# Attention and feed-forward block: new order of the work, mixed keys in two ways, first and last pair done differently

## What was changed

For the second sequence of each pair, ScalarE stores the transposed input a second time, scaled by 1 - mu_k (`xm1`); VectorE makes the mix `xk1` of it, and TensorE multiplies that once with the unscaled transposed key weights. In the first pair six of the score products go to GpSimd, which reads a copy of the queries made with one more matmul and one more ScalarE copy for each sequence. In the last pair VectorE's additional value products read PSUM and not the ScalarE copy, and its last norm and residual are VectorE's, with only the power on GpSimd. The order of the steps of all engines is new: among other things each slot's score sums are all done in the slot before. Below, the VectorE order is shown; those of TensorE, ScalarE and GpSimd change alike.

```diff
         def value_direct(par, s, n):
 
-            w = WINDOWS.index((n, OFFS[n] // NJ))
-            return nc.vector.tensor_tensor(
-                pv[s][:, n, :, :].rearrange("p j (h d) -> p j h d", d=DH),
-                sc_ps[:, w, :].rearrange("p (j s h) -> p j s h", s=2, h=H)[:, :, s, :].unsqueeze(3)
-                .broadcast_to([P, NJ, H, DH]),
-                v_sb[par][s][:, :].rearrange("p (j h d) -> p j h d", h=H, d=DH), ALU.mult)
-
-        def value_single(eng, par, s, n):
-
             for js, blocks, jt, w in value_pieces(n):
-                last = eng.tensor_tensor(
+                done = nc.vector.tensor_tensor(
+                    pv[s][:, n, js:js + blocks, :].rearrange("p j (h d) -> p j h d", d=DH),
+                    sc_ps[:, w, :].rearrange("p (j s h) -> p j s h", s=2, h=H)[:, jt:jt + blocks, s, :].unsqueeze(3)
+                    .broadcast_to([P, blocks, H, DH]),
+                    v_sb[par][s][:, js * C:(js + blocks) * C].rearrange("p (j h d) -> p j h d", h=H, d=DH), ALU.mult)
+            return done
+
+        def value_single(par, s, n):
+
+            for js, blocks, jt, w in value_pieces(n):
+                last = nc.gpsimd.tensor_tensor(
                     pv[s][:, n, js:js + blocks, :].rearrange("p j (h d) -> p (j h) d", d=DH),
                     probT[s][:, w, jt * H:(jt + blocks) * H].unsqueeze(2).broadcast_to([P, blocks * H, DH]),
                     v_sb[par][s][:, js * C:(js + blocks) * C].rearrange("p (m d) -> p m d", d=DH),
@@ -274,7 +282,7 @@
...
+                first_score_products(0, 2)
+                first_score_products(1, 1)
...
+            def first_score_products(s, chunk):
+
+                pool.wait_ge(q_kept, s + 1)
+                pool.wait_ge(k_ready, nth(first, s))
+                for n in QK_CHUNKS[chunk]:
+                    a = OFFS[n] // NJ
+                    last = nc.gpsimd.tensor_tensor(qk[s][:, n, :, a:P], attT[s][:, :, a:P], k_sb[s][:, :, 0:P - a], ALU.mult)
+                last.then_inc(qk_pool, 1)
 
...
+            def last_scale4(s):
+
+                pool.wait_ge(mv_ready["ln4"], nth(eighth, s))
+                scale("ln4", nth(eighth, s), slice(s, s + 1), mv["ln4"][:, s:s + 1, :, 1], eps4_col).then_inc(coef_ready["ln4"], 1)
...
-            def score_products(pair, s, chunk):
+            def score_products(pair, s, chunk, steps=1):
 
                 dve.wait_ge(q_done, nth(pair, s))
                 dve.wait_ge(k_ready, nth(pair, s))
+                source = at_ps[0] if pair is first and s else q_ps
                 for n in QK_CHUNKS[chunk]:
...
             def value_products_moved(s, n):
 
-                dve.wait_ge(probT_ready, nth(eighth, s))
-                value_single(nc.vector, 1, s, PV_POOL[n]).then_inc(pv_dve[s], 1)
+                dve.wait_ge(probT_ready, nth(eighth, 1))
+                value_direct(1, s, PV_POOL[n]).then_inc(pv_dve[s], 1)
+
+            def mix(pair):
+
+                dve.wait_ge(xm_ready, pairs(pair))
+                dve.wait_ge(xe_ready, nth(pair, 1))
+
+                for p0, blocks, before_col in ((0, 1, 2 + P * (NJ - 1)), (1, 1, 1), (2, NJ - 2, 2 + P)):
+                    last = nc.vector.scalar_tensor_tensor(
+                        xk1[:, P * p0:P * (p0 + blocks)], xe[1][:, 2 + P * p0:2 + P * (p0 + blocks)], mu_col[:, 1:2],
+                        xm1[:, before_col:before_col + P * blocks], ALU.mult, ALU.add)
+                last.then_inc(xk_ready, 1)
 
...
+            def last_subtract_mean(s):
+
+                dve.wait_ge(mv_ready["ln4"], nth(eighth, s))
+                dve.wait_ge(out_ready, nth(seventh, s))
+                for j in range(NJ):
+                    last = nc.vector.tensor_scalar(un[s][:, j, :], u[s][:, j, :], mv["ln4"][:, s, j, 0:1], None, ALU.subtract)
+                last.then_inc(un_last, 1)
+
+            def last_residual2(s):
+
+                dve.wait_ge(un_last, s + 1)
+                dve.wait_ge(coef_ready["ln4"], nth(eighth, s))
+                dve.wait_ge(out_free[1], 16 * (PAIRS // 2))
+                for j in range(NJ):
+                    last = nc.vector.scalar_tensor_tensor(o_sb[1][:, s, j, :], un[s][:, j, :], rstd["ln4"][:, s, j:j + 1],
+                                                          x1[1][s][:, j, :], ALU.mult, ALU.add)
+                last.then_inc(out_last, 1)
 
...
             def slot(f, b, c):
+                score_products(b, 0, 2)
                 score_products(b, 0, 0)
-                score_products(b, 0, 1)
-                score_products(b, 0, 2)
                 statistics_x(f, 0)
-                score_products(b, 1, 1)
                 residual1(c, 0)
                 score_products(b, 1, 2)
                 score_products(b, 1, 0)
+                score_products(b, 1, 1)
                 residual1(c, 1)
                 subtract_max(b, 0)
                 subtract_max(b, 1)
@@ -636,47 +687,54 @@
                 invert_sum(b, 1)
                 statistics_x(f, 1)
                 gate(c, 0)
+                mix(c)
+                value_products(b, 0, 1)
                 value_products(b, 0, 0)
-                value_products(b, 1, 0)
-                value_products(b, 0, 1)
                 value_products(b, 1, 1)
                 statistics_u(c, 0)
+                value_products(b, 1, 0)
                 gate(c, 1)
                 statistics_u(c, 1)
+                score_products(f, 0, 1)
 
...
-                gate(seventh, 0)
+                mix(seventh)
                 value_products(eighth, 0, 1)
-                value_products(eighth, 1, 0)
+                value_products_moved(0, 4)
                 value_products_moved(0, 3)
-                value_products_moved(0, 4)
                 value_products_moved(0, 5)
                 value_products(eighth, 0, 0)
+                value_products_moved(1, 4)
                 value_products_moved(1, 5)
+                gate(seventh, 0)
+                statistics_u(seventh, 0)
+                value_products(eighth, 1, 0)
+                value_products_moved(1, 3)
                 value_products(eighth, 1, 1)
-                statistics_u(seventh, 0)
-                value_products_moved(1, 3)
-                value_products_moved(1, 4)
                 residual1(eighth, 0)
                 gate(seventh, 1)
+                statistics_u(seventh, 1)
                 residual1(eighth, 1)
-                statistics_u(seventh, 1)
                 gate(eighth, 0)
+                mix(eighth)
                 statistics_u(eighth, 0)
+                last_subtract_mean(0)
+                last_residual2(0)
                 gate(eighth, 1)
                 statistics_u(eighth, 1)
+                last_subtract_mean(1)
+                last_residual2(1)
...
+            def keep_queries(s):
+
+                act.wait_ge(q_copied, s + 1)
+                nc.scalar.activation(attT[s][:, :, :], ff_ps[:, :, :], ACT.Identity, bias=b_col[:, 0:1]).then_inc(q_kept, 1)
...
+            def scaled_x1(pair):
+
+                act.wait_ge(xn2T_ps, nth(pair, 1))
+                nc.scalar.activation(xm1[:, 2:2 + T], at_ps[1][:, :, :].rearrange("p j t -> p (j t)"), ACT.Copy,
+                                     scale=one_minus_mu[:, 1:2]).then_inc(xm_ready, 1)
...
+            def copy_queries(s):
+                if s:
+                    pe.wait_ge(q_kept, 1)
+                nc.tensor.matmul(ff_ps[:, :, :], w_qkv[:, 0:C], xnT[s][:, :, :], start=True, stop=True).then_inc(q_copied, 1)
+
...
             def scores(pair, s, chunk, rank, final=False):
 
                 offsets = slice(QK_CHUNKS[chunk][0], QK_CHUNKS[chunk][-1] + 1)
-                pe.wait_ge(qk_ready[s], count(pair, len(QK_CHUNKS), rank))
+                if rank:
+                    pe.wait_ge(qk_ready[s], count(pair, len(QK_CHUNKS), rank))
+                else:
+                    pe.wait_ge(qk_pool, s + 1)
...
             def ffn_keys(pair, s):
+                if s:
+                    pe.wait_ge(xk_ready, pairs(pair))
+                    nc.tensor.matmul(ff_ps[:, :, :], wk_t[:, :], xk1[:, :], start=True, stop=True).then_inc(kk_ps, 1)
+                    return
                 pe.wait_ge(xe_ready, nth(pair, s))
                 nc.tensor.matmul(ff_ps[:, :, :], wk_cur[:, :], xe[s][:, 2:2 + T], start=True, stop=False)
...
+                pe.wait_ge(th_ready, nth(eighth, 0))
+                ffn_gate(eighth, 1)
                 pe.wait_ge(u_ready, nth(eighth, 0))
                 ffn_keys(eighth, 1)
-                pe.wait_ge(th_ready, nth(eighth, 0))
-                ffn_gate(eighth, 1)
+                keep_clock(free, 5)
                 ffn_values(eighth, 1)
 
             schedule(pe, begin, slot, end)
```

More of the change, by code:

```diff
@@ L276, in _ @@
             for s in range(2):
-                sp.wait_ge(out_ready, nth((last, 1), s))
+                sp.wait_ge(out_last, s + 1)
                 sp.dma_start(out_v[PAIRS - 1, :, s, :], o_sb[1][:, s, :, :].rearrange("p j c -> p (j c)"))\
```

(163 more changed lines are left out.)

182 lines of the change are left out of this document (88 added, 94 removed).

## What the kernel has to compute

```python
def _L0_attn_ref(x, W_qkv, b_qkv, W_proj, b_proj):
    q, k, v = split_heads(x @ W_qkv + b_qkv)
    attn = jnp.einsum('bhtd,bhsd->bhts', q, k) * scale
    # fenwick_mask, cut to its causal part: token i sees i, i-1, i-2, i-4, ..., i-256
    attn = jnp.where(mask[None, None], attn, -jnp.inf)
    attn = jax.nn.softmax(attn, axis=-1)
    out = merge_heads(jnp.einsum('bhts,bhsd->bhtd', attn, v))
    return out @ W_proj + b_proj

def _L0_ffn_ref(x, W_r, W_k, W_v, mu_r, mu_k):
    x_prev = jnp.concatenate([jnp.zeros((B, 1, C), x.dtype), x[:, :-1, :]], axis=1)
    xr = mu_r * x + (1.0 - mu_r) * x_prev
    xk = mu_k * x + (1.0 - mu_k) * x_prev
    r = jax.nn.sigmoid(jnp.einsum('btc,dc->btd', xr, W_r))
    k_act = jnp.square(jax.nn.relu(jnp.einsum('btc,dc->btd', xk, W_k)))
    return r * jnp.einsum('btc,dc->btd', k_act, W_v)

x = x + _layernorm(_L0_attn_ref(_layernorm(x), W_qkv, b_qkv, W_proj, b_proj))
x = x + _layernorm(_L0_ffn_ref(_layernorm(x), W_r, W_k, W_v, mu_r, mu_k))
```

## The kernel as it stood

| | |
|---|---|
| median of three runs | 322.27 us |
| profiled execution: time, span | 324.12 us, 322.3 us |
| TensorE busy | 296.7 us, 92% |
| VectorE busy | 268.4 us, 83% |
| GpSimd busy | 222.5 us, 69% |
| ScalarE busy | 215.4 us, 67% |
| score products, VectorE (L568) | 192 operations, mean 610 ns |
| residual of a 128x128 block, VectorE (L608) | 64 operations, mean 344 ns |
| power of four columns, GpSimd (L321) | 23 operations, mean 1199 ns |
| chain that ended last, by engine | PE 56%, ACT 19%, DVE 14%, POOL 4% |

### Profiler output for the unedited kernel

One profiled execution on the slowest core, in us unless ns is written; L12 is line 12 of the kernel. 1 busy time (PEld: TensorE's weight loads), 2 busy tenths in 40 slices (PEclk: granted clock), 3 DMA queues, 4 the chain that ended last, 5 costly groups with the idle time before them and its releaser, 6 DMA issues.

```text
span 322.3 us, 6704 instructions
## 1 busy us (share of the span) xinstructions
PE 296.7 (92%) x2265; PEld 233.3 (72%) x2265; DVE 268.4 (83%) x709; ACT 215.4 (67%) x607; POOL 222.5 (69%) x329
## 2 busy tenths in 40 slices
PE   7899999999999999899999999999989998969870
PEld 7467885688758885778668875888577866969760
DVE  5899999979997999799997999799979898792240
ACT  1322635886788587868787678858786879218882
POOL 6103695499858996699659975899669965645535
PEclk9999999999999999999999999999999999979996
DMA  6210012000310030101210031001010101000011
GB/s 175 87 67 0 3 66 67 1 2 0 132 65 2 2 111 21 65 0 65 65 65 0 0 130 65 0 0 65 3 63 0 65 0 67 0 0 2 1 68 66
DMA packets 7219, 13.35 MB, mean 41 GB/s; under 512 B 1312, under 2 KB 2080, under 8 KB 7200
## 3 DMA queue, kind: packets, MB, share of 16 engines
q1 hardware_dynamic: 5216, 8.85, 7.8%
q10 hardware_dynamic: 1984, 4.26, 3.6%
HBM read 4.72 MB, written 4.19 MB: 28 GB/s over the span
## 4 chain that ended last, share of the span: by engine, by line
PE 56%; ACT 19%; DVE 14%; POOL 4%; issue 3%; DVEq 2%; DMA 1%; POOLq 0%; ACTq 0%
PE at_ps L946 19%; PE sc_ps L930 10%; DVE pv L224 7%; ACT xn L784 4%; PE xk_ps L912 4%; ACT xn L703 4%; PE q_ps L917 4%; PE at_ps L971 4%; PE at_ps L977 3%; ACT prob L737 3%; PE xk_ps L922 3%; PE ff_ps L998 2%; DVEq L540 2%; DVE pv L233 2%; ACT kact L763 2%
## 5 line engine op out<-in xcount | busy, mean ns | idle before, releaser
L568 DVE SCALAR_TENSOR_TENSOR qk<-q_ps,b_col,k_sb 128x384 f32<-128x384 f32 (+5 forms) x192 | 102.9, 610 | 4.4 <-PE q_ps L917 4.1
L233 POOL TENSOR_TENSOR pv<-probT,v_sb 128x512 f32<-128x512 f32 (+3 forms) x118 | 99.1, 875 | 7.5 <-ACT probT L741 7.5
L946 PEld LDWEIGHTS at_ps<-ident,pv 128*128 128x128 f32 x640 | 73.2, 143 | 16.7 <-issue 8.5
L946 PE MATMUL at_ps<-ident,pv 128*128 128x128 f32 x640 | 79.6, 277 | 3.2 <-DVE pv L224 2.7
L376 POOL TENSOR_TENSOR ln_rstd<-ln_var,minus_half 128x4 f32<-128x4 f32 x16 | 16.2, 1015 | 37.2 <-ACT xn L784 37.2
L224 DVE TENSOR_TENSOR pv<-sc_ps,v_sb 128x512 f32<-128x512 f32 x64 | 39.1, 682 | 0.7 <-PE sc_ps L939 0.7
L930 PE MATMUL sc_ps<-qk,head_sum 128*32 128x512 f32 (+1 forms) x384 | 38.3, 526 | 0.1
L768 ACT ACTIVATE attT<-at_ps,b_col 128x512 f32<-128x512 f32 x16 | 11.0, 689 | 29.8 <-PE at_ps L946 29.5
L616 DVE SCALAR_TENSOR_TENSOR u<-th,ff_ps 128x512 f32<-128x512 f32 x16 | 11.0, 686 | 22.5 <-ACT th L757 15.6
L983 PE MATMUL xk_ps<-wr_cur,xe 128*128 128x128 f32 x128 | 25.4, 280 | 3.8 <-ACT v_sb L732 3.8
L321 POOL TENSOR_TENSOR ln_rstd<-ln_veps,minus_half 128x4 f32<-128x4 f32 (+1 forms) x23 | 27.6, 1199 | 1.8
(11 more groups left out here) (102 smaller groups left out, 588.9 us busy)
## 6 DMA issues: line engine op xcount, KB each, us to landing
x_sb<-in_L_attn_x SPq DMA_DIRECT2D x16, 256.0 KB, 2.8
x_res<-x_sb ACTq DMA_DIRECT2D x8, 512.0 KB, 2.9
out<-o_sb SPq DMA_DIRECT2D x7, 512.0 KB, 2.8
out<-o_sb SPq DMA_DIRECT2D x2, 256.0 KB, 2.0
w_qkv<-in_L_attn_W_qkv SPq DMA_DIRECT2D x1, 192.0 KB, 3.9
w_proj<-in_L_attn_W_proj SPq DMA_DIRECT2D x1, 64.0 KB, 5.5
bp_all<-in_L_attn_b_proj ACTq DMA_DIRECT2D x1, 64.0 KB, 5.6
w_ffn<-in_L_ffn_W_r SPq DMA_DIRECT2D x1, 64.0 KB, 4.4
```

The lines of the kernel that those rows point to most:

```text
L233: last = eng.tensor_tensor(pv[s][:, n, js:js + blocks, :].rearrange("p j (h d) -> p (j h) d", d=DH), probT[s][:, w, jt * H:(jt + blocks) * ...
L568: last = nc.vector.scalar_tensor_tensor(qk[s][:, n, jt, pt], q_ps[:, jt, pt], b_col[:, 0:1], k_sb[s][:, js, ps], ALU.add, ALU.mult)
L946: done = nc.tensor.matmul(at_ps[s][:, jt, :], pv[s][:, m, js, :], ident2[:, P - a:2 * P - a], start=opens and jt == 0, stop=closes and jt ...
```

## Measured

New time over old: 0.969, so faster.

The new kernel takes 313.41 us (median; 313.38 to 313.47) beside 323.19 us for the kernel before (322.26 to 325.26): a ratio of 0.969, 95% interval 0.965 to 0.974, so it is about 3% faster. Over all sets the kernel before takes 322.3 to 322.5 us, 323.8 to 324.1 or about 325.2, with a mean granted clock of 0.992, 0.987 and 0.978, so part of the 9.8 us is TensorE's clock, and beside the 322.3 us the gain is 8.9. The profiled execution took 313.47 us, its span is 311.7 us.

The account below looks back on a forecast made before the run. TensorE's own work was taken to set the steady pace, VectorE to limit the first 27 us. Terms: 322.3 - 5 - 3 - 2 - 1.7 = 310.6, called 311 us; range 306 to 316.5 us.

Parts of the forecast that it names:

- the four terms: Savings summed over the whole kernel: loop 5 us, beginning 3 us, last pair 2 us, very end 1.7 us.
- the beginning: Up to 27 us: six VectorE score products, 0.61 us each on the mean, go to GpSimd, saving 3 us.
- the last pair: TensorE waits for value products; six from PSUM cost VectorE about 5 us for 8, less the mix: 2 us saved.
- The loop: Steady pairs: three key matmuls dropped, 0.89 us of TensorE; 0.8 us a slot taken, 5 us for six slots.
- can hide: In each slot, ScalarE's copy and VectorE's mix can hide behind gate matmuls and attention sums ahead of the keys.
- the strongest way to a slower time: Copy and mix (1.7 us) lie open ahead of TensorE's keys; each slot grows about 2 us for 0.9 saved: 325 us.
- VectorE is the limit up to 27 us: In the kernel's beginning VectorE sets the pace, busy 25.22 of the first 30 us.
- The tail: Very end: ScalarE's pass and GpSimd's last addition give way to four VectorE operations of 0.34 us; 1.7 us saved.
- the later last keys: At the very end, the last keys come later and return some 0.4 us of the saving.

## Looking back

### Why the prediction was right, and where it was wrong

The forecast was 311 us, 306 to 316.5; 313.4 us were measured. The direction and the range were right. The forecast of 311 is near for two reasons that cancel: one of the four terms (the beginning, 3 us) was wrong as a whole, and another (the last pair, 2 us for 5.6) was far too small. That part of the agreement is luck.

**The main cause** is twofold, and each half was shown by undoing it. With the keys of both sequences from two sets of weights again, the new kernel takes 319.43 us, 6.0 more. With the last pair's extra products read from the ScalarE copy again, it takes 318.95 us, 5.5 more. The last norm is worth 1.5 us (314.89 us with it undone), the shared score products -0.3 us (313.13 us without). The new order without all of these takes 326.95 us, 3.1 us more than the kernel before had in the same set (323.84). The parts add up to 6.0 + 5.5 + 1.5 - 0.3 = 12.7 us, beside 13.5 us between 326.95 and the new kernel, so 0.8 us belong to no single part. With the order's 3.1 us taken off, 13.5 leaves 10.4 us, the gain over the 323.84 us; over the 323.19 us of the first set it was 9.8. The prices of the halves hold in the new order only: in the old one the mix makes the kernel slower. The new source alone in the old order was not run. Of the 5.5 us, 1.6 are the clock: one execution of that kernel kept it up and took 317.32 us.

**The loop: 0.8 us a slot was forecast, 0.73 measured (34.91 to 34.18), 4.4 us in all.** The reason holds: TensorE's own work sets the pace (33.80 us busy of a pair's 34.89 before, 33.02 of 34.16 after), and 0.89 us of it went. That the copy and the mix "can hide" is true only by the new order, which the forecast did not weigh. In the old order the mix alone made each pair 0.89 us longer, 329.56 us for 323.94: the mix stood between the gate product and the value products, and these, which the chain of waits runs through, started 0.92 us later. The danger that was named as the strongest way to a slower time, that the mix lies open in every slot, is therefore real: each pair came 1.8 us later than the dropped work alone would have it, beside the forecast of about 2. (The 325 us named for it do not follow: 1.1 us in six slots are 6.6 us, less 6.7 for start and end, about 322.) By the rows it is the earlier gate product that keeps it away (0.28 us after the transposes start and not 1.32), so that the mix runs while TensorE still transposes. No run moved that product alone.

**The beginning: 3 us were forecast, none came.** That VectorE is the limit up to 27 us was right: with all products on VectorE, TensorE waits 2.8 us for them on the way through the score sums and ends them at 27.2 us. The step that failed is that 3 us taken off VectorE are 3 us off the stage, with nothing in the sum for what sharing adds elsewhere. VectorE did lose 3.6 us of work, but the sums were over at 27.5 us. TensorE starts them 3.4 us later: one more matmul for the copied queries of each of the two sequences (2.0 us), a wait of 0.87 us for the copy, and 0.6 us more of waiting for the second transposed input, ahead of which ScalarE now makes its first copy of the queries. From there TensorE works without a wait. Without any sharing the time is 313.13 us. About 2 us of fillers (matmuls that only keep the clock up) also stand ahead of the sums; what the stage would take without them stays open. TensorE's busy share said little here: 15.0 of its 26.84 busy us in the first 30 us of the kernel before are fillers.

**The last pair: 2 us were forecast, the stretch from the last transposes to the last copy of the normalized input (`xe`, made by ScalarE) became 5.6 us shorter** (32.3 to 26.6 us). The term was mis-sized three times. First, the difference in VectorE's own time is 3.7 us for the ten pieces (8.3 us from the copy, 4.6 from PSUM, by the groups) and not 3. Second, the mix cost nothing there, as it ran under the transposes. Third, the wait of TensorE that went away had a price behind it: after 2.68 us without work TensorE's granted clock was 0.50, the 1.2 GHz level of its two, for about 3 us, and 0.63 on the mean of 4.6 us. The 24 matmuls there took 4.51 us for the 2.8 us that they take at full clock (28 such took 3.22 us), an estimate of 1.7 us. The three together, 0.7 and 1.0 and 1.7 us, are 3.4 of the 3.6 us that the forecast was short. The Trainium skill, page "TensorE: Matmul & The Clock Gate", section "Part 1: The HAM clock gate", says that an idle TensorE is put to half its clock; the traces agree, with the clock at 0.50 for a time behind both waits (means of 0.63 before, 0.71 in the kernel with the old source) and at 1.00 in the same place of the new kernel, where there is no wait.

**The tail: 1.7 us were forecast, 0.8 measured** (from the last copy of the normalized input to the end 14.9 us, then 14.1). The pass and the addition that fell away gave 2.2 us from the last gate product to the end. But that product starts 1.5 us later, and only 0.4 us of it was forecast, for the later last keys; those cost 0.7 us. The other 0.75 us is VectorE's residual of the other sequence ahead of it; with the norm as before the gate product starts that much earlier. One operation of that residual took 1294 ns and not 342 beside a GpSimd addition, and by that the whole 0.75 us can be explained. (The forecast's own figures, 2.0 less 0.4, give 1.6 and not 1.7.)

### What to carry to other kernels

A move that takes work from the limiting engine pays only if the work added elsewhere starts early enough: find the gap in which it fits first, and treat order and move as one change. Before taking work from the engine that limits a stretch, add up what the move gives the others to do, and when they can start it; a busy share with fillers in it does not tell. A wait of TensorE can cost more than its length, when the clock behind it falls (1.7 us here behind 2.68), and VectorE operations that can read PSUM are better kept from reading both inputs in SBUF beside a busy GpSimd.

### What the runs showed of the hardware

- A VectorE operation with both inputs in SBUF was held up by GpSimd's large operations that had begun: a residual of 128x128 took 1294 ns for 342 and ended 0.14 us after GpSimd's addition. In the beginning of the new kernel the same shows for a subtraction of 128x128, 1.30 us beside GpSimd's product of 128x640 and 0.29 us after it:

```profile
32.23 2.56 POOL L420 TENSOR_TENSOR prob<-prob,inv 128x640 f32<-128x640 f32 x2 [5.42 <-DVE inv L611]
33.63 1.30 DVE L514 TENSOR_TENSOR bp_rest<-bp_c,bp_part 128x128 f32<-128x128 f32 x1
35.23 0.29 DVE L518 TENSOR_TENSOR bp_rest<-bp_rest,bp_part 128x128 f32<-128x128 f32 x1
```

- A value product of 128x384 from the SBUF copy took 0.96 us beside GpSimd's and 0.54 us after them; thirteen value products with one input in PSUM took 5.73 us beside GpSimd's, 678 ns for each of 128x512. The Trainium skill, page "SBUF — State Buffer", section "Who interferes with whom", says that a VectorE instruction with two SBUF inputs contends with a GpSimd instruction that reads SBUF; these rows agree.
- Not every GpSimd operation does it: the three mixing operations, both inputs in SBUF, took 1.00 us beside GpSimd's power of 128x8 (134.56 to 136.20 us, inputs in SBUF too) and 1.01 us with GpSimd idle (271.54 us). There the rule as quoted does not show, and these figures decide.
- GpSimd feels it too: its six value products took 7.42 us beside VectorE's products from the copy and 6.27 us beside those from PSUM.
- Behind waits of TensorE of 2.7 us (kernel before) and 3.4 us (last pair's products from the copy again) in the end, the granted clock was 0.63 and 0.71 on the mean of 4.6 and 5.8 us, with about 3 us of it at 0.50. One of four executions of the latter kept its clock, and was 1.6 us faster. A wait of 0.9 us in each slot of the kernel with the mix alone left it at 1.00.
